# Three banks for the key products of the attention and two for its maxima, in place of two and three

**Profile.** The page is one execution under the profiler, slowest core; times in us unless marked ns, Lnnn a source line. Parts: engine busy times, 40 slices in busy tenths (PEclk is TensorE's granted clock), DMA queues, the critical chain, the costliest instruction groups (busy, mean ns, idle before and its releaser), DMA issues.

```text
span 777.6 us, 12803 instructions
## 1 busy us (share of the span) xinstructions
PE 640.7 (82%) x3536; PEld 492.0 (63%) x3536; DVE 510.7 (66%) x2026; ACT 385.1 (50%) x870; POOL 312.5 (40%) x367
## 2 busy tenths in 40 slices
PE   7793777777777779768979889889959899898997
PEld 6583655555555568646645445679848667676775
DVE  5917899999999992785747765645532555725454
ACT  4404677777776731434377554544411356303564
POOL 2205999999999960450000314254420100200000
PEclk9997999999999999877899987999989899997999
DMA  8955700000000000001112032522163001000011
GB/s 326 347 256 227 258 0 0 0 0 0 0 0 0 0 2 1 13 0 37 37 36 71 24 100 94 181 69 64 42 237 162 4 14 28 17 1 8 21 31 43
DMA packets 25716, 53.49 MB, mean 69 GB/s; under 512 B 5050, under 2 KB 22028, under 8 KB 25036
## 3 DMA queue, kind: packets, MB, share of 16 engines
q1 hardware_dynamic: 24044, 49.62, 18.1%
q0 software_dynamic: 1632, 3.37, 1.3%
HBM read 40.99 MB, written 19.96 MB: 78 GB/s over the span
## 4 chain that ended last, share of the span: by engine, by line
PE 47%; POOL 17%; DVE 14%; issue 12%; ACT 4%; DMA 4%; POOLq 0%; SPq 0%; DVEq 0%; ACTq 0%
POOL rss L1495 12%; POOL work L1490 4%; PE bank L1083 4%; PE bank L1077 4%; PE bank L691 4%; PE bank L808 3%; PE bank L687 3%; PE bank L688 3%; DMA work<-in_adj_t 2%; PE bank L980 2%; PE bank L905 2%; DVE mxc L1929 2%; PE bank L940 2%; PE bank L747 2%; PE bank L748 2%
## 5 line engine op out<-in xcount | busy, mean ns | idle before, releaser
L722 PE MATMUL bank<-ident,work 128*128 128x128 f32 x330 | 63.3, 297 | 67.5 <-ACT work L1160 65.0
L1490 POOL TENSOR_TENSOR work<-work 128x384 f32<-128x384 f32 x120 | 112.1, 935 | 5.7 <-ACT work L1156 1.8
L716 PE MATMUL bank<-f_m,work 128*128 128x128 f32 x660 | 103.1, 291 | 0.0
L1495 POOL TENSOR_TENSOR rss<-mv,power 128x3 f32<-128x3 f32 x120 | 99.1, 826 | 1.1 <-DVE mv L2179 1.1
L2167 DVE SCALAR_TENSOR_TENSOR work<-bank,rss,f_b 128x128 f32<-128x128 f32 x330 | 94.4, 339 | 5.5 <-POOL rss L1495 4.6
L722 PEld LDWEIGHTS bank<-ident,work 128*128 128x128 f32 x330 | 34.6, 143 | 90.3 <-ACT work L1160 77.9
L1156 ACT ACTIVATE work<-work 128x384 f32<-128x384 f32 x120 | 59.5, 496 | 64.8 <-DVE work L2167 58.2
L716 PEld LDWEIGHTS bank<-f_m,work 128*128 128x128 f32 x660 | 84.0, 193 | 11.6 <-ACT work L1164 7.9
L1388 ACT ACTIVATE work<-bank,pcol 128x512 f32<-128x512 f32 (+1 forms) x84 | 59.6, 726 | 32.2 <-PE bank L749 24.0
L2174 DVE BATCH_NORM_STATS2 stats<-work 128x6 f32<-128x128 f32 x330 | 74.5, 279 | 0.0
L1698 DVE SCALAR_TENSOR_TENSOR x<-bank,wcol,x 128x128 f32<-128x128 f32 x154 | 43.4, 344 | 31.5 <-PE bank L1083 31.5
(11 more groups left out here) (336 smaller groups left out, 1411.2 us busy)
## 6 DMA issues: line engine op xcount, KB each, us to landing
adj_lo_store<-adj_lo SPq DMA_DIRECT2D x1, 7744.0 KB, 21.6
slots_store<-in_slots SPq DMA_DIRECT2D x1, 7735.0 KB, 27.7
work<-in_adj_t SPq DMA_DIRECT2D x10, 704.0 KB, 9.8
adj_lo<-adj_lo_store SPq DMA_DIRECT2D x2, 2816.0 KB, 16.1
w_both<-in_moe_w SPq DMA_DIRECT2D x16, 171.0 KB, 2.4
work<-in_moe_w SPq DMA_DIRECT2D x16, 171.0 KB, 2.4
adj_lo<-adj_lo_store SPq DMA_DIRECT2D x3, 704.0 KB, 5.4
work<-slots_store SPq DMA_DIRECT2D x29, 65.0 KB, 1.9
```

The costliest lines, as they stand in the source:

```text
L716: last = mm(tile(PS[NF + g], n), tile(R[2], t), f0_m[:], start=True, stop=True)
L722: last = nc.tensor.transpose(tile(PS[g], n), tile(R[0], t), ident[:])
L1490: nc.gpsimd.tensor_tensor(R[0][:, c], R[0][:, c], R[1][:, c], ALU.add).then_inc(s_h1, 1)
L1495: nc.gpsimd.tensor_tensor(rss[:, c], mv[:, c, 1], power[:, c], ALU.pow).then_inc(s_hr, 1)
```

**Timings so far.**

| what | value |
|---|---|
| median of three runs | 779.93 us |
| profiled execution: its time, its span | 779.5 us, 777.6 us |
| TensorE busy | 640.7 us, 82% |
| VectorE busy | 510.7 us, 66% |
| ScalarE busy | 385.1 us, 50% |
| GpSimd busy | 312.5 us, 40% |
| exponentials of the keys, first and last start | 366.9 us, 481.5 us |
| granted TensorE clock, mean | 0.936 |

**Task.**

```python
h = _rmsnorm(x, ln1_w)
...
q = q * cos + _rotate_half(q) * sin
k = k * cos + _rotate_half(k) * sin
...
scores = jnp.einsum('bhtd,bhsd->bhts', q, k) / jnp.sqrt(jnp.float32(HD))
scores = jnp.where(causal[None, None], scores, jnp.float32(-1e+30))
att = jax.nn.softmax(scores, axis=-1)
y = jnp.einsum('bhts,bhsd->bhtd', att, v).transpose(0, 2, 1, 3).reshape(Bx, Tx, Cx)
x = x + y @ wo.T
flat = _rmsnorm(x, ln2_w).reshape(-1, Cx)
probs = jax.nn.softmax(flat @ router_w.T, axis=-1)
tp, ti = jax.lax.top_k(probs, TOPK)
```

**Patch.** Maxima use banks 0 and 1, and wait for the reduction two before them. Keys rotate through banks 3, 4 and 2, and wait for the exponential three before them. The routing of the second group, which used bank 2, goes to bank 0. Nothing else is changed: every product, exponential and reduction and their order on each engine stay.

```diff
@@ -417,7 +417,8 @@
 
         ROW_BANK = (7, 7, 0)
         OUT_BANK = (7, 1, 5)
-        ROUTE_BANK = (7, 2, 5)
+        ROUTE_BANK = (7, 0, 5)
+        KEY_BANK = (3, 4, 2)
         TILE_BANK = (5, 4, 6)
         STACKS = HEADS + KV_HEADS
 
@@ -934,9 +935,9 @@
             for kind, g, h, item in schedule:
                 if kind == "max":
                     t, k0, width, c = item
-                    if n_max >= 3:
-                        pe.wait_ge(s_mxr, n_max - 2)
-                    dst = PS[n_max % 3]
+                    if n_max >= 2:
+                        pe.wait_ge(s_mxr, n_max - 1)
+                    dst = PS[n_max % 2]
                     last = mm(dst[:, 0:width], QS[h][g][0:96, (t - 4 * g) * P:(t - 4 * g + 1) * P], KS[h // 2][0:96, k0:k0 + width], start=True, stop=c < g)
                     if c == g:
                         last = mm(dst[:, width - nodes(t):width], ident_r[:], mask[:, 0:nodes(t)], start=False, stop=True)
@@ -973,9 +974,9 @@
                         pe.wait_ge(s_mrow, g + 1)
                         pe.wait_ge(s_vc, NG)
                         pe.wait_ge(s_pads, 1 + KV_HEADS)
-                    if n_key >= 2:
-                        pe.wait_ge(s_e, n_key - 1)
-                    dst = PS[3 + n_key % 2]
+                    if n_key >= 3:
+                        pe.wait_ge(s_e, n_key - 2)
+                    dst = PS[KEY_BANK[n_key % 3]]
                     diagonal = kt >= 4 * g
                     last = mm(dst[:, 0:NODES[g] - o], KS[h // 2][:, kt * P:(kt + 1) * P], QS[h][g][:, o:NODES[g]],
                               start=True, stop=not diagonal)
@@ -1322,7 +1323,7 @@
                     act.wait_ge(s_sc, n_key + 1)
                     if n_key >= 4:
                         act.wait_ge(s_pv, n_key - 3)
-                    nc.scalar.activation(PT[n_key % 4][:, 0:NODES[g] - o], PS[3 + n_key % 2][:, 0:NODES[g] - o], ACT.Exp,
+                    nc.scalar.activation(PT[n_key % 4][:, 0:NODES[g] - o], PS[KEY_BANK[n_key % 3]][:, 0:NODES[g] - o], ACT.Exp,
                                          scale=float(HD) ** -0.5).then_inc(s_e, 1)
                     n_key += 1
                     if finished and h % 2 == 1 and kt == (0 if finished in sums_on_vector else 1):
@@ -1926,7 +1927,7 @@
                     if kind == "max":
                         t, k0, width, c = item
                         dve.wait_ge(s_mx, n_max + 1)
-                        nc.vector.tensor_reduce(mxc[:, t * HEADS + h, c:c + 1], PS[n_max % 3][:, 0:width], AX.X, ALU.max).then_inc(s_mxr, 1)
+                        nc.vector.tensor_reduce(mxc[:, t * HEADS + h, c:c + 1], PS[n_max % 2][:, 0:width], AX.X, ALU.max).then_inc(s_mxr, 1)
                         n_max += 1
                     elif kind == "minus":
 
```

**Effect.** The kernel now needs 2.2% more time.

The changed kernel takes 797.43 us (median of four runs, 794.0 to 802.23) beside 781.21 us (also four runs) for the kernel before: a ratio of 1.0223, 95% interval 1.0137 to 1.0308. It is 16 us slower.

The account below looks back on a forecast made before the run. From 360 to 483 us it took no engine as the limit throughout, with TensorE's fixed issue order letting late exponentials or maxima hold up what follows. 779.9 - 2.5 + 1.5 gave about 779 us, range 774 to 784.

Parts of the forecast that it names:

- The third key bank shortens waits for the exponentials: Key products, 360 to 483 us: second of a pair waits only for the first exponential before; eight waits, 2.5 us gained.
- Two maximum banks still overlap: Products for the maxima run only two reductions ahead; with a reduction of 0.69 us and a product of 0.50, still overlapping.
- The reciprocal of 3.35 us: VectorE, second group: queue shrinks from three maxima to two; one 0.5 us product at three to four places, 1.5 us lost.
- The changed banks are used only from 360 us: Claimed the changed banks are used only from 360 to 483 us of the kernel.
- The clock: TensorE's granted clock, read as 0.81 from 367 to 385 us and 0.67 in the last 18 us; no change priced.
- The strongest way to slower: Each of 17 waits for a reduction grows 0.5 us, delaying keys: 8.5 us, 788 us; slower by over 1%: chance 0.10.
- The route bank costs nothing: Second group's routing moves to a bank free by then, at no cost.

**Why the prediction was wrong.**

The prediction was 779 us, no change, from 774 to 784. The kernel takes 797.43 us. **The main cause is the third bank taken from the maxima: with two banks for the maxima and nothing else changed the kernel took 796.35 us beside 781.5 us before.** TensorE and VectorE then hand the pieces over with nothing in store, TensorE stands idle for some 0.4 us again and again, and its granted clock falls from a mean of 0.87 to 0.61 in the stretch where the first group's keys and the second group's maxima run. That stretch grew from 25.5 to 35.2 us, and 8.5 of the 9.7 us are the same products run at the lower clock.

- *The third key bank shortens waits for the exponentials, worth 2.5 us.* The mechanism is there, but its size was put too high. Such waits of the key products fell from 7.1 to 2.7 us; yet with two maximum banks and only two key banks they were down to 4.7 us as well, as TensorE came later. In the last group's stretch they fell only from 2.6 to 2.1 us, and to 1.9 us with three key banks in that group alone. That stretch fell from 44.1 to 42.4 us, but it also took 42.7 us, at the same granted clock of 0.84, in a kernel with two key banks. With three key banks in the last group alone the whole time shows no gain (ratio 0.9996, 0.996 to 1.0031).
- *Two maximum banks still overlap, since a product takes 0.50 us and a reduction 0.69 us.* This step failed. The durations are right, but they say only what a steady alternation would do. The maxima come unevenly, with key and value products between them in TensorE's fixed order, and with two banks the third maximum of a burst stands until the first is reduced. In the stretch that lost most, TensorE waited 0.38 to 0.46 us and VectorE then 0.26 to 0.40 us. The products for the maxima waited 16 times, 8.8 us, in place of 2 times, 1.2 us. With reductions cut from 0.69 to 0.29 us, this stretch with the changed banks was only 2.4 us longer than with the banks before, in place of 9.7 us.
- *The reciprocal of 3.35 us costs one product of 0.5 us at three to four places, 1.5 us in all.* This term was mis-sized. After one reciprocal alone TensorE stood for 4.0 us (2.5 us with two maximum banks and the keys as before), where the longest such wait was 1.0 us. The second group's stretch grew by 5.4 us, of which 3.1 us are busy time at a lower clock.
- *The changed banks are used only from 360 us.* They are used earlier, by the maxima of the first group. The stretch that holds these grew from 19.1 to 20.4 us, and to 20.1 us with two maximum banks alone; the prediction had no term for it.
- *The clock.* The prediction read 0.81 and 0.67 as given and priced nothing for its change. This is the largest missing term. With two maximum banks and 32 useless products put into the gaps, the first stretch took 31.3 us at a clock of 0.95, where it took 36.6 us at 0.58 without them: more work, less time. With short reductions and no added work the granted clock of this stretch, from the row copies, was 0.83 with the changed banks beside 0.81 with those before. Four such products in a row took 0.95 us elsewhere in the trace of before, so 32 are some 7.6 us of work, an estimate; the 5.8 us by which 31.3 exceeds the 25.5 us of before is less than that. The Trainium skill, page "TensorE: Matmul & The Clock Gate", section "A second HAM failure mode: psum-queue depth-cycling", describes such a pattern in another kernel: cycling through banks makes TensorE idle briefly between groups of products often enough that the clock swings between its two levels. The trace after agrees: 3.89 of 5 us busy at 2.4 GHz, then 1.2 GHz for most of the next 15 us. But the kernel before held the full clock through 10 us with TensorE busy for 3.98 and 3.85 of 5, so what decides whether such gaps end in a fall stays open.
- *The strongest way to slower: each of the 17 waits grows by 0.5 us, 788 us.* The right place and the right direction, but still 9 us short: it counts neither the 16 new waits of the weight loads (33 in place of 17) nor the clock. It was given a chance of 0.10.
- *The route bank costs nothing.* This held: the kernel with the route bank moved and three key banks in the last group took 782.27 us, the same as before within 0.4%.

**What to carry to other kernels.**

A bank rotation between two engines that hand work over in a fixed order needs a piece in store: it is not enough to compare one product with one reduction. Go through the order of the list and ask, at each burst and at each long instruction of the consumer, whether the producer still finds a free bank. Where TensorE would then idle in short gaps, price the same products at half the clock as well; here that was seven times the added idle time in the stretch that lost most (8.5 against 1.2 us). A bank is best taken where its owner has no work, as in the last group, where the maxima's banks are free; here that cost nothing, and it gained nothing that the whole time shows.

**What the runs showed of the hardware.**

Useless work made a stretch shorter: 32 added products of 512 columns cut it from 36.6 to 31.3 us, with a granted clock of 0.95 in place of 0.58. Gaps of only about 0.4 us, with TensorE busy in 3.89 of 5 us, stood ahead of a fall from 2.4 to 1.2 GHz; but with 3.98 and 3.85 of 5 us busy, the kernel before kept 2.4 GHz through 10 us, so the busy time alone does not foretell the fall. Little of the gain is seen at the end: the stretch was 5.2 us shorter and the whole attention 5.0 us, and the median of the whole kernel fell by 1.4 us, less than its runs differ among themselves. The length of a stretch can move with the clock alone: the last group's took 44.1 us at a granted clock of 0.81 and 42.7 us at 0.84, with the same banks and the same 2.6 us of waits for its keys.
